# A graph layer's adjacency blocks: edge chunks in fp32r, weights kept as two parts in the edge records

**Trace summary.** The page is one execution under the profiler, slowest core; times in us unless marked ns, Lnnn a source line. Parts: engine busy times, 40 slices in busy tenths (PEclk is TensorE's granted clock), DMA queues, the critical chain, the costliest instruction groups (busy, mean ns, idle before and its releaser), DMA issues.

```text
span 1676.6 us, 25491 instructions
## 1 busy us (share of the span) xinstructions
PE 1455.0 (87%) x7996; PEld 1258.7 (75%) x7996; DVE 964.1 (58%) x2373; ACT 463.8 (28%) x1185; POOL 569.9 (34%) x474
## 2 busy tenths in 40 slices
PE   2489999879988899999987999760999999999996
PEld 2367888757878699899975777630988987987984
DVE  7956556556453578888886555394165355346341
ACT  2112011212021255655552000102143333334220
POOL 1788888888887000000001111025031231231210
PEclk9999999989999889999998999755999999999998
DMA  4222022222022300000017333307175584584541
GB/s 144 63 65 53 3 52 34 54 44 53 3 52 34 120 13 14 17 17 20 13 33 195 119 126 98 124 1 221 47 229 139 145 243 135 159 235 147 157 123 33
DMA packets 70969, 149.98 MB, mean 89 GB/s; under 512 B 20291, under 2 KB 30699, under 8 KB 70890
## 3 DMA queue, kind: packets, MB, share of 16 engines
q1 hardware_dynamic: 45281, 108.63, 20.8%
q0 software_dynamic: 23600, 38.82, 11.0%
q10 hardware_dynamic: 2009, 1.51, 0.3%
HBM read 116.24 MB, written 34.91 MB: 90 GB/s over the span
## 4 chain that ended last, share of the span: by engine, by line
PE 74%; DVE 13%; DMA 5%; issue 4%; ACT 1%; POOL 1%; DVEq 1%; ACTq 0%; SPq 0%; POOLq 0%; PEldq 0%
PE P L1193 20%; PE P L1194 19%; PE P L1195 19%; PE P L1326 7%; PE P L1327 3%; PE P L1413 1%; PE P L1372 1%; DMA yraw<-y_d 1%; DMA bq<-bqkv 1%; DVE s_lo L790 1%; PE P L1258 1%; DVE hits L1113 1%; PE P L1218 1%; PE P L1272 1%; DMA attn_d<-sa 1%
## 5 line engine op out<-in xcount | busy, mean ns | idle before, releaser
L663 POOL DMA_INDIRECT rec_d<-rec,place_e x320 | 404.5, 1264 | 136.8 <-issue 136.8
L1193 PE MATMUL P<-s_hi,xt_hi 128*125 128x512 f32 x480 | 206.3, 430 | 7.9 <-DVE s_lo L790 7.9
L1194 PE MATMUL P<-s_lo,xt_hi 128*125 128x512 f32 x480 | 194.1, 404 | 0.0
L1195 PE MATMUL P<-s_hi,xt_lo 128*125 128x512 f32 x480 | 193.5, 403 | 0.0
L674 POOL TENSOR_TENSOR xt<-xt,at 125x1024 f32<-125x1024 f32 x10 | 24.0, 2397 | 478.6 <-DMA at<-attn_d 478.6
L1326 PE MATMUL P<-mvt,ohs 128*125 128x127 f32 x832 | 180.2, 308 | 5.1 <-DVE ohs L944 4.7
L1193 PE MATMUL P<-ex_hi,s_hi 128*128 128x392 f32 x512 | 176.7, 345 | 5.3 <-PE P L1195 5.3
L1194 PE MATMUL P<-ex_lo,s_hi 128*128 128x392 f32 x512 | 175.2, 342 | 0.0
L1195 PE MATMUL P<-ex_hi,s_lo 128*128 128x392 f32 x512 | 174.6, 341 | 0.0
L725 POOL DMA_INDIRECT out<-arow,places_tok x32 | 41.3, 1289 | 336.2 <-DVE arow L1164 330.9
L960 DVE TENSOR_TENSOR adj<-adj,P 125x129 f32 x416 | 118.2, 284 | 58.1 <-PE P L1327 35.8
(11 more groups left out here) (226 smaller groups left out, 2881.3 us busy)
## 6 DMA issues: line engine op xcount, KB each, us to landing
raw<-wmain SPq DMA_DIRECT2D x32, 512.0 KB, 5.4
raw<-wpre SPq DMA_DIRECT2D x32, 512.0 KB, 5.3
raw<-wgate SPq DMA_DIRECT2D x32, 512.0 KB, 4.3
raw<-wpost SPq DMA_DIRECT2D x32, 512.0 KB, 4.6
rec_d<-rec,place_e POOLq DMA_INDIRECT x320, 2.6
attn_d<-sa SPq DMA_DIRECT2D x8, 625.0 KB
xin<-x SPq DMA_DIRECT2D x10, 448.0 KB
y_d<-t_b SPq DMA_DIRECT2D x20, 224.0 KB
```

Source lines behind the costliest of these rows:

```text
L663: pool.indirect_dma_start(out=rec_d, out_offset=bass.IndirectOffsetOnAxis(ap=place_e[:, k:k + 1], axis=0), in_=rec[:, k, :], in_offset=Non ...
L1193: mm(out, lh, rh, start=first, stop=False)
L1194: mm(out, lh, rl_, start=False, stop=False)
L1195: return mm(out, ll, rh, start=False, stop=last)
```

**Timings so far.**

- median of 3 runs: 1691.87 us (1675.93 to 1692.52)
- profiled execution: 1678.33 us
- span of the profile: 1676.6 us
- mean granted TensorE clock: 0.932
- TensorE matmul busy (PE): 1455.0 us, 87%
- TensorE weight load busy (PEld): 1258.7 us, 75%
- VectorE busy (DVE): 964.1 us, 58%
- ScalarE busy (ACT): 463.8 us, 28%
- GpSimd busy (POOL): 569.9 us, 34%

**Computes.**

```python
w_out = segment_sum(edge_w, src); w_in = segment_sum(edge_w, dst)
c = edge_w * rsqrt(w_out[src] * w_in[dst])
deg_out = clip(segment_sum(ones, src), 1.0); deg_in = clip(segment_sum(ones, dst), 1.0)
msg = (x * rsqrt(deg_out)[:, None])[src] * c[:, None]
agg = segment_sum(msg, dst) * rsqrt(deg_in)[:, None]
return relu(agg @ W + b)
```

**Change tried.** The weight of an edge is stored in its record as two fp32r parts, and the two places are stored counted from one, with -1 in empty records. A chunk is now three fp32r matmuls: the target one-hot times the record itself (four columns: sums of both places and of both weight parts), and the source one-hot times the weighted target one-hot by high part and by low part, which add up in PSUM. The edge count per target is found by dividing its sum of places by the place. ScalarE makes the product by the high part, GpSimd that by the low part. VectorE builds a one-hot for four chunks in one instruction, first the two builds of a group and then its four additions. The loops of VectorE and ScalarE over the groups are unrolled, and the groups are spread evenly over the steps of the tiles from the third on. `adj` blocks have 132 columns in place of 129. The projection's output passes through one buffer (`ty`) instead of two. The diff, cut to its core:

```diff
-GT0 = 3
-GL = (NGR - 2) // (2 * NT - GT0) // 2
-BW = 129
+GT0 = 2
+BW = 132
+RB = 2
...
+        rl = at(CST, [128, NCH, 4], FR, "rl")
+        ohd = at(CST + 6656, [128, 2, CG, TT + 1], FR, "ohd")
+        ohs = at(CST + 10688, [128, 2, CG, TT], FR, "ohs")
+        mv_hi = at(CST + 14688, [128, 2, CG, 128], FR, "mv_hi")
+        mv_lo = at(CST + 18784, [128, 2, CG, TT + 1], FR, "mv_lo")
+        ty = at(CST + 22816, [TT, SC], F32, "ty")
...
-        zero = at(EBO + 512, [128, NCH], F32, "zero")
+        minus = at(EBO + 512, [128, NCH], FR, "minus")
...
+        SPOTS = 8 * (2 * NT - GT0)
+
+        def groups_at(n, s):
+
+            at_ = 8 * (n - GT0) + s
+            return [k for k in range(NGR) if n >= GT0 and k * SPOTS // NGR == at_]
...
-            def weighted(p, n):
-
+            def weighted(k):
+
+                act.wait_ge(ohd_ok, k + 1)
                 for c in range(CG):
-                    if c % 2 == 0:
-                        act.wait_ge(ohd_ok, n * 2 + (1 + c // 2))
-                        act.copy(mvt[:, p, c:c + 2, TT:TT + 2], rl[:, bass.ds(n * CG + c, 2), 2:4]).then_inc(act_step, 1)
-                    act.activation(mvt[:, p, c, 0:TT], ohd[:, p, c, 0:TT], ACT.Copy,
-                                   scale=rl[:, bass.ds(n * CG + c, 1), 2]).then_inc(mv_ok, 1)
+                    act.activation(mv_hi[:, k % 2, c, 0:TT + 1], ohd[:, k % 2, c, :].bitcast(F32), ACT.Copy,
+                                   scale=rl[:, k * CG + c, 2:3].bitcast(F32)).then_inc(hi_w, 1)
 
             act.wait_ge(phiq_ok, 24)
             for n in range(2 * NT):
-                if n >= GT0:
-                    with act.Fori(0, GL) as it:
-                        for p in range(2):
-                            weighted(p, it * 2 + (2 * GL * (n - GT0) + 2 + p))
-                if n == NT - 1:
-                    split_hi(7, s0_hi)
+                for j in range(8):
+                    for k in groups_at(n, j):
+                        if k == 0:
+                            weighted(0)
+                        if k + 1 < NGR:
+                            weighted(k + 1)
+                    if n == NT - 1:
+                        split_hi(7, s0_hi, slots=(j,))
                 act.wait_ge(proj, HG * UNITS + n + 1)
-                if n >= 2:
-                    act.wait_ge(y_st[n % 2], 32 * (n // 2))
-                act.copy(t_b[0:TT, n % 2, :], P[0:TT, n % 4, :]).then_inc(g_evac, 1)
-                if n == GT0 - 1:
-                    for p in range(2):
-                        weighted(p, p)
+                if n >= 1:
+                    act.wait_ge(y_st[(n - 1) % 2], 32 * ((n + 1) // 2))
...
+            for k in range(NGR):
+                pool.wait_ge(ohd_ok, k + 1)
+                nc.gpsimd.tensor_tensor(mv_lo[:, k % 2, :, :], ohd[:, k % 2, :, :].bitcast(F32),
+                                        rl[:, k * CG:(k + 1) * CG, 3:4].bitcast(F32).broadcast_to([128, CG, TT + 1]),
+                                        ALU.mult).then_inc(lo_w, 1)
...
-            v.tensor_copy(rec[:, :, 2], wc[:, :])
-            v.memset(rec[:, :, 3:4], 1.0)
+            steps.then(v.tensor_copy(rec[:, :, 2], wc[:, :]))
+            v.tensor_tensor(rec[:, :, 3], wc[:, :], rec[:, :, 2].bitcast(F32), ALU.subtract)
+            v.tensor_scalar(rec[:, :, 0:2], rec[:, :, 0:2].bitcast(F32), 1.0, None, ALU.add)
...
-            v.memset(rstd[:, 0:1], 0.0).then_inc(adj_sum, 2 * CG)
+            v.tensor_scalar(iota[:, :], iota[:, :], 1.0, None, ALU.add).then_inc(adj_sum, 1)
+            v.memset(ohd[:, :, :, TT:TT + 1].bitcast(F32), 1.0)
+            v.memset(mv_hi[:, :, :, TT + 1:TT + 2].bitcast(F32), 1.0)
+            v.memset(mv_hi[:, :, :, TT + 2:128].bitcast(F32), 0.0).then_inc(adj_sum, 1)
+            dve.wait_ge(adj_sum, 2)
             dve.wait_ge(rl_in, 16)
 
-            def one_hots(p, n, k):
-
-                a, oh, done = ((1, ohd, ohd_ok), (0, ohs, ohs_ok))[k // 2]
-                h = k % 2
-                v.tensor_tensor(oh[:, p, 2 * h:2 * h + 2, 0:TT], iota[:, None, :].broadcast_to([128, 2, TT]),
-                                rl[:, bass.ds(n * CG + 2 * h, 2), a:a + 1].broadcast_to([128, 2, TT]), ALU.is_equal).then_inc(done, 1)
-
-            off_regs = [dve.alloc_register(f"off{k}") for k in range(2 * CG)]
-
-            def offsets(n):
-
-                dve.reg_load(off_regs, offs[0:1, bass.ds(n * CG, 2 * CG)])
-                return [nc.snap(r, min_val=0, max_val=(NB - 1) * BW) for r in off_regs]
-
-            def add_blocks(p, n, at_, more=True):
-
-                dve.wait_ge(ch_mm, n + 1)
-                for c in range(CG):
-                    blk = adj[:, bass.ds(at_[CG * p + c], BW)]
-                    dve.wait_ge(adj_sum, n * CG + (2 * CG + c))
-                    v.tensor_tensor(blk, blk, P[0:TT, 4 + 2 * p + c // 2, (c % 2) * BW:(c % 2 + 1) * BW], ALU.add).then_inc(adj_sum, 1)
-                    if more:
-                        one_hots(p, n + 2, c)
-
-            for p in range(2):
-                for k in range(4):
-                    one_hots(p, p, k)
-            for k in range(2 * NT - GT0):
-                if k + GT0 == NT:
-                    split_lo(7, s0_hi, s0_lo)
-                with dve.Fori(0, GL) as it:
-                    at_ = offsets(it * 2 + 2 * GL * k)
-                    for p in range(2):
-                        add_blocks(p, it * 2 + (2 * GL * k + p), at_)
-            at_ = offsets(NGR - 2)
-            for p in range(2):
-                add_blocks(p, NGR - 2 + p, at_, more=False)
-
-            dve.wait_ge(adj_sum, NCH + 2 * CG)
+            def one_hots(k):
+
+                for a, oh, done in ((1, ohd, ohd_ok), (0, ohs, ohs_ok)):
+                    v.tensor_tensor(oh[:, k % 2, :, 0:TT], iota[:, None, :].broadcast_to([128, CG, TT]),
+                                    rl[:, k * CG:(k + 1) * CG, a:a + 1].bitcast(F32).broadcast_to([128, CG, TT]),
+                                    ALU.is_equal).then_inc(done, 1)
+
+            block_at = [dve.alloc_register(f"block_at{k}") for k in range(RB * CG)]
+            for k in range(2):
+                one_hots(k)
+            for n in range(2 * NT):
+                for j in range(8):
+                    for k in groups_at(n, j):
+                        if k % RB == 0:
+                            dve.reg_load(block_at, offs[0:1, k * CG:(k + RB) * CG])
+                            first = [nc.snap(r, min_val=0, max_val=(NB - 1) * BW) for r in block_at]
+                        dve.wait_ge(ch_mm, k + 1)
+                        if k + 2 < NGR:
+                            one_hots(k + 2)
+                        for c in range(CG):
+                            blk = adj[:, bass.ds(first[k % RB * CG + c], BW)]
+                            dve.wait_ge(adj_sum, k * CG + c + 2)
+                            v.tensor_tensor(blk, blk, P[0:TT, 4 + 2 * (k % 2) + c // 2, c % 2 * BW:(c % 2 + 1) * BW],
+                                            ALU.add).then_inc(adj_sum, 1)
+                    if n == NT - 1:
+                        split_lo(7, s0_hi, s0_lo, (j,))
+
+            dve.wait_ge(adj_sum, NCH + 2)
             a4 = adj[:, :].rearrange("p (d s c) -> p d s c", d=NT, s=NT)
             v.tensor_reduce(nrm[:, 0, :], a4[:, :, :, TT].rearrange("p d s -> p s d"), X, ALU.add)
             v.tensor_reduce(nrm[:, 1, :], a4[:, :, :, TT + 1].rearrange("p d s -> p s d"), X, ALU.add)
-            v.tensor_reduce(nrm[:, 2, :], a4[:, :, :, TT + 2], X, ALU.add)
-            steps.then(v.tensor_reduce(nrm[:, 3, :], a4[:, :, :, TT + 3], X, ALU.add))
+            v.reciprocal(pcol[:, :], pcol[:, :])
+            v.tensor_reduce(nrm[:, 2, :], a4[:, :, :, TT + 5], X, ALU.add)
+            steps.then(v.tensor_reduce(nsc[:, 0, :], a4[:, :, :, TT + 6], X, ALU.add))
+            steps.then(v.tensor_reduce(nrm[:, 3, :], a4[:, :, :, TT + 4], X, ALU.add))
+            v.tensor_tensor(nrm[:, 2, :], nrm[:, 2, :], nsc[:, 0, :], ALU.add)
+            steps.then(v.tensor_scalar(nrm[:, 3, :], nrm[:, 3, :], pcol[:, 0:1], None, ALU.mult))
...
-            def chunk_group(p, n):
-                pe.wait_ge(adj_sum, n * CG + CG)
+            def chunk_group(k):
+
+                p = k % 2
+                pe.wait_ge(adj_sum, (k - 2) * CG + CG + 2 if k >= 2 else 2)
+                pe.wait_ge(ohd_ok, k + 1)
                 for c in range(CG):
-                    pe.wait_ge(ohs_ok, n * 2 + (1 + c // 2))
-                    pe.wait_ge(mv_ok, n * CG + (c + 1))
-                    b, a = 4 + 2 * p + c // 2, (c % 2) * BW
-                    mm(P[0:TT, b, a:a + TT + 2], ohs[:, p, c, 0:TT], mvt[:, p, c, 0:TT + 2], start=True, stop=True)
-                    ins = mm(P[0:TT, b, a + TT + 2:a + BW], ohd[:, p, c, 0:TT], mvt[:, p, c, TT:TT + 2], start=True, stop=True)
+                    b, a = 4 + 2 * p + c // 2, c % 2 * BW
+                    mm(P[0:TT, b, a + TT + 3:a + BW], ohd[:, p, c, 0:TT], rl[:, k * CG + c, :], start=True, stop=True)
```

(81 more changed lines are left out.)

**Forecast.** The prediction took VectorE to bound the changed edge stage: 104 groups of 2.95 us make 307, with the weight split 312 against 287.5, about 24 us more. From the profiled 1678 and median 1692 together it gave 1708 us, range 1665 to 1745.

**After the run.** Run time went up by 3.8%.

The changed kernel takes 1746.99 us (median of four runs, 1744.82 to 1750.31), the kernel before 1683.9 us beside it (median of four, 1672.35 to 1692.52). The ratio is 1.0381, with a 95% interval from 1.0299 to 1.0462: slower. The forecast was 1708 us.

What follows compares the result with a forecast made beforehand.

Steps and rivals of the forecast that it cites:

- TensorE sets the end of the stage before: Edge stage, 586.5 to 874.0 us: edge chunks and projection share TensorE, busy 283 of 287.5 us, VectorE 229.
- a group falls from 1.87 to about 1.40 us: TensorE, group of four chunks: 12 loads left of 16, each at a pass's present cost; 104 groups free 49 us.
- The risk that short fp32r matmuls are dearer than an fp32 pass: TensorE's edge chunks: a risk on the slow side that short fp32r matmuls cost more than a pass now; no size given.
- neither ScalarE nor GpSimd sets the pace: Edge stage: ScalarE loses its small copies, GpSimd gets one product a group; neither should set the pace.
- VectorE needs 2.95 us a group: VectorE, edge stage: two builds of 0.58 and 1.5 for additions make 2.65, with 0.3 for addresses 2.95 us.
- three steps of 0.42 between dependent additions: VectorE's four additions in a row, each waiting for the one before: three steps of 0.42, a last of 0.28, 1.55 us.
- 0.3 for half a reading of addresses: VectorE, each group: 0.3 us added to 2.65 for half a reading of eight addresses.
- The gap inside the 5.29 us: VectorE before the change: two groups take 5.29 us, among it a gap of 0.89 at the reading of eight addresses.
- about 24 us slower: Edge stage: VectorE's order takes back all that TensorE gives; 312 us where the stage has 287.5 now.
- the sum: Edge stage at VectorE's pace: 104 groups of 2.95 make 307 us, with 5 for the weight split 312.
- The other side: VectorE: unrolling hides address reading and most addition latency, 2.3 us a group, about 1655 us; faster by over 1%: 0.20.

**Why the prediction was wrong.**

The main cause of the 3.8% is VectorE's new order. It builds the one-hots of a group first and then does the group's four additions. These stand in a row and each waits for the one before, 1.56 us where four additions without waits between them take 0.88. VectorE then needs 3.00 us a group, TensorE at full clock 2.23, and the idle time that is left on TensorE lets its clock fall: the mean granted clock of the stage went from 0.97 to 0.70, which by an estimate is 1.2 GHz for some 60% of it. The stage of the edge chunks grew from 291.1 to 366.3 us. With the waits between the additions alone taken away (three of the four blocks went to side places) the kernel took 1645.87 instead of 1746.99 us. With only the new order put into the kernel before (one build for four chunks, both builds, then the additions), in plain fp32, it took 1761.99 us, against a median of 1687.28 for the kernel before beside it.

- That TensorE sets the end of the stage before, and that a group falls from 1.87 to about 1.40 us on it: right. Counted the same way, from weight load to weight load, it is 1.42 us at full clock. The risk that short fp32r matmuls are dearer than an fp32 pass did not come.
- That neither ScalarE nor GpSimd sets the pace: right for the changed kernel. With VectorE's old order put back on it, though, GpSimd's product by the low weight parts held up one build in each group, 1.26 us instead of 0.41, and the time stayed at 1744.74. Without that product the old order took 1650.21.
- That VectorE needs 2.95 us a group, with three steps of 0.42 between dependent additions and 0.3 for half a reading of addresses: right, 3.00 measured. Nothing of the latency was hidden by unrolling, and 0.60 us of each reading stayed. The gap inside the 5.29 us that the prediction counted for two groups of the kernel before is one of 0.98 us that the profile puts down to a wait for TensorE; the 2.95 does not rest on it.
- That this makes the kernel about 24 us slower: the term was right, the sum wasn't. With six more matmuls in each group, which nobody reads, the clock was 1.00 from 600 us on, VectorE kept its 3.01 us a group, and the stage took 319.6 us, 28.5 more than in the kernel before. The median was 1704.91 us, 17.6 above the kernel before beside it, so a kernel that pays for VectorE's pace alone came out near the forecast 1708.
- The step that failed is the last one: the sum ended at VectorE's pace and took TensorE's clock to be what it was before. It had no term for what TensorE's slack does to the clock. That term is 42 us, the difference between the changed kernel and the one with the six matmuls more (1746.99 and 1704.91 us); in the stage itself it is 46.7 us (366.3 and 319.6). The range ended at 1745, two microseconds short.
- The other side, that unrolled code would hide the reading of addresses and most of the additions' latency, with 2.3 us a group and about 1655 us: the price was about right, but the condition did not hold. The time came only when the waits were taken away (1645.87 us).

How the two states feed each other is seen in the trace of the changed kernel. At full clock TensorE is through with its work early, waits for additions (busy 8.55 of the 10 us from 650; between 600 and 860 us no matmul waited longer than 1.1 us), and the clock falls; at half clock it needs 4.50 us a group, VectorE is no longer in the way, TensorE is busy all the time, and after a while the clock rises again. The Trainium skill, "TensorE: Matmul & The Clock Gate", section "A second HAM failure mode: psum-queue depth-cycling", tells of a kernel whose short pauses between groups of matmuls came often enough for the clock to swing between its two levels. The trace agrees: 1.00 in the window from 650 to 660 us, 0.51 from 670 to 680, a mean of 0.70 over the stage. The other reading, that the mix of short fp32r matmuls can't hold the clock, fell: with one addition of four left in, the same matmuls ran for 220 us at 1.00, TensorE busy for 219.3 of them.

**What to carry to other kernels.**

When the engine that bounds a stage is TensorE and a change relieves it, work out which engine comes next and by how much: slack on TensorE is not free if it costs the clock, and here the stage lost 46.7 us to the clock beside the 28.5 of the new pace. Instructions on one engine that wait for each other belong between others that don't; in the kernel before each build of one-hots stood between two additions and hid the latency of the first. Before putting such an order back, look at what else now runs beside it: here the changed kernel's new product on GpSimd held up one build in each group, and the old order alone won nothing (1744.74 against 1746.99 us).

**What the runs showed of the hardware that was not expected.**

- Adding matmuls that nobody reads made the kernel 42 us faster (1746.99 to 1704.91), as they kept TensorE at full clock.
- A clock that had fallen came back late: with no wait at all TensorE worked for 30 us at 0.50 before it rose (592 to 622 us of the kernel with one addition of four). With the new order in the kernel before, in plain fp32, it was 0.50 from 590 to 610 us, also with TensorE busy all the time. With six unread matmuls more in each group the clock was at 0.85 on average in the ten microseconds from 590 us and at 1.00 from 600. What brings it back was not isolated.
- A build of one-hots on VectorE that starts while GpSimd's product runs is over 0.28 us after the product, 1.26 us instead of 0.41, while an addition, which takes one of its inputs from PSUM, is not held up: four in a row take 1.56 us with the product beside the first three, and took 1.55 in the kernel before, where no product runs. By the Trainium skill, "SBUF — State Buffer", section "SBUF: two separate sides", a VectorE instruction with two inputs in SBUF and a GpSimd instruction that reads SBUF shut each other out for the whole of the one that started first. The trace agrees both ways: without the product all these builds took 0.41 us, and a product that starts while a build of 0.67 us runs takes 1.40 us instead of 1.03.
